# Fourth PV product of a slot issued directly behind the third, in an attention and mixture-of-experts kernel

### Which function is being tuned?

```python
qkv = target @ w_qkv
scores = jnp.einsum('bhqd,bhkd->bhqk', q, k) * (1.0 / np.sqrt(HD))
scores = scores * causal - (1.0 - causal) * NEG
attn = jax.nn.softmax(scores, axis=-1)
out = jnp.einsum('bhqk,bhkd->bhqd', attn, v)
...
x = x + _L0_attn_ref(_layernorm(x, axis=-1), ...)
x = x + _L0_ffn_ref(_layernorm(x, axis=-1), ...)
```

### Which lines change?

In SLOT the entry ("PVL", 3) moves from behind ("S", 4) to directly behind ("PVL", 2). On TensorE the order PVL 2, M, S 4, PVL 3, U 2 becomes PVL 2, PVL 3, M, S 4, U 2. The other engines have no part in PVL, and their order stays. The list DRAIN of the last step is the same as before.

```diff
 SLOT = [
-    ("S", 0), ("PVL", 1), ("S", 1), ("U", 0), ("x", 0), ("S", 2), ("U", 1), ("S", 3), ("x", 1), ("PVL", 2),
-    ("SEL", 0), ("M", 0), ("S", 4), ("PVL", 3), ("U", 2), ("OE", 0), ("x", 2), ("x", 3), ("S", 5), ("S", 6), ("U", 3),
+    ("S", 0), ("PVL", 1), ("S", 1), ("U", 0), ("x", 0), ("S", 2), ("U", 1), ("S", 3), ("x", 1), ("PVL", 2), ("PVL", 3),
+    ("SEL", 0), ("M", 0), ("S", 4), ("U", 2), ("OE", 0), ("x", 2), ("x", 3), ("S", 5), ("S", 6), ("U", 3),
     ("N", 0), ("S", 7), ("SEL", 1), ("S", 8), ("x", 4), ("U", 4), ("S", 9), ("PV", 0), ("U", 5), ("SEL", 2), ("x", 5),
     ("S", 10), ("SPLIT", 0), ("SEL", 3), ("x", 6),
 ]
```

### What does the profiler show before the change?

How to read it: one execution, slowest core, us unless ns; L and a number is a source line. 1 busy time by engine, 2 the same in 40 slices (tenths; PEclk the granted TensorE clock), 3 DMA queues, 4 the chain that set the end, 5 groups by cost and what they waited for, 6 DMA issues and landing times.

```text
span 662.4 us, 16934 instructions
## 1 busy us (share of the span) xinstructions
PE 514.6 (78%) x4293; PEld 339.0 (51%) x4326; DVE 497.0 (75%) x1552; ACT 347.1 (52%) x819; POOL 331.5 (50%) x491
## 2 busy tenths in 40 slices
PE   0238999889789789789788898822499999999930
PEld 0014445445345345345344354311399999999930
DVE  4537786988988988989989689475267777777736
ACT  2304766666566566576566566600155565656520
POOL 7102345343674674674574465754144545454543
PEclk9999999999999999999999899955599999999975
DMA  2343533333244244334348330372222222222138
GB/s 62 87 119 82 146 90 97 90 113 96 83 129 100 86 125 102 98 104 109 100 145 219 102 98 10 120 298 76 73 59 65 61 60 67 59 61 64 56 100 280
DMA packets 61936, 67.78 MB, mean 102 GB/s; under 512 B 8402, under 2 KB 52245, under 8 KB 59456
## 3 DMA queue, kind: packets, MB, share of 16 engines
q1 hardware_dynamic: 56128, 58.22, 31.4%
q0 software_dynamic: 4608, 8.47, 3.8%
q10 hardware_dynamic: 1152, 0.53, 0.3%
HBM read 44.63 MB, written 21.12 MB: 99 GB/s over the span
## 4 chain that ended last, share of the span: by engine, by line
PE 48%; DVE 24%; issue 12%; DMA 6%; POOL 5%; ACT 2%; SPq 1%; DVEq 1%; POOLq 0%; ACTq 0%
PE pU L950 10%; PE pS L960 9%; PE pO L802 7%; PE pU L832 6%; PE pS L818 5%; DVE nmax L1020 3%; PE pU L836 2%; PE pM L790 2%; POOL routed_rows L620 2%; DVE nmax L1025 2%; DVE z L1096 2%; DVE stats L1057 2%; PE pM L880 2%; DVE resid L1041 1%; PE pM L941 1%
## 5 line engine op out<-in xcount | busy, mean ns | idle before, releaser
L669 ACT ACTIVATE pr<-pS 128x512 f32<-128x512 f32 (+1 forms) x352 | 188.4, 559 | 98.1 <-PE pS L818 89.6
L832 PE MATMUL pU<-ks,qs 96*128 96x512 bf16 (+3 forms) x512 | 116.5, 308 | 32.2 <-DMA ks<-k_parts 17.8
L633 POOL DMA_INDIRECT result_rows<-yg,ydest x80 | 79.5, 994 | 91.6 <-ACT yg L748 78.8
L592 POOL TENSOR_SCALAR_AFFINE_SELECT pr<-pr 128x512 f32<-128x512 f32 x128 | 81.4, 640 | 77.8 <-ACT pr L669 77.2
L818 PE MATMUL pS<-qs,ks 128*128 128x256 bf16 (+3 forms) x480 | 106.0, 296 | 1.8 <-ACT pr L669 1.7
L1020 DVE TENSOR_REDUCE nmax<-pU 128x2 f32<-128x1024 f32 x64 | 78.3, 1223 | 35.4 <-PE pU L836 32.2
L802 PE MATMUL pO<-pr,va 128*9 128x512 f32 (+3 forms) x1024 | 93.1, 436 | 14.9 <-POOL pr L592 7.5
L832 PEld LDWEIGHTS pU<-ks,qs 96*128 96x128 bf16 x512 | 45.8, 100 | 91.7 <-issue 26.8
L620 POOL DMA_INDIRECT routed_rows<-rows,dest x64 | 63.9, 998 | 48.5 <-DVE res_row L1165 35.1
L960 PE MATMUL pS<-qs,xnT 128*128 x640 | 84.8, 275 | 0.1
L836 PE MATMUL pU<-maskneg,identb 128*128 128x256 bf16 (+1 forms) x320 | 82.4, 258 | 0.0
(11 more groups left out here) (163 smaller groups left out, 817.6 us busy)
## 6 DMA issues: line engine op xcount, KB each, us to landing
ks<-k_parts SPq DMA_DIRECT2D x48, 192.0 KB
qs<-q_parts SPq DMA_DIRECT2D x16, 384.0 KB
xg<-routed_rows SPq DMA_DIRECT2D x80, 65.0 KB, 1.8
w1s<-L_ffn_W SPq DMA_DIRECT2D x4, 1024.0 KB, 6.3
ks<-result_rows SPq DMA_DIRECT2D x8, 512.0 KB, 6.8
q_parts<-parts SPq DMA_DIRECT2D x16, 192.0 KB, 2.8
k_parts<-parts SPq DMA_DIRECT2D x16, 192.0 KB, 2.7
qs<-q_parts SPq DMA_DIRECT2D x16, 192.0 KB
```

What stands on the lines that cost most here:

```text
L592: pool.affine_select(out=diag, in_=diag, compare_op=ALU.is_ge, fill=0.0, base=0, pattern=[[0, G], [1, P]], channel_multiplier=-1).then_inc ...
L633: pool.indirect_dma_start(results[:, :], bass.IndirectOffsetOnAxis(ap=ydest[q][:, 0:1], axis=0), yg[q % 2][:, :], None, bounds_check=2 * B ...
L669: act.activation(prob_of[kb][:, h:h + nh, :], pS[:, (g + i) % 2, 0:nh * QN[kb]].rearrange("p (h q) -> p h q", h=nh), ACT.Exp, scale=SCALE) ...
L832: pe.matmul(dst, qs[0:MROW, p1, h, qt * P:(qt + 1) * P], ks[0:MROW, p1, h, 0:(qt + 1) * P], start=start, stop=False, skip_group_check=True)
```

### How fast was the old version?

| | before |
|---|---|
| time, median of 3 (lowest to highest) | 663.69 us (662.63 to 664.01) |
| the profiled execution | 664.13 us, span 662.4 us |
| PE busy | 514.6 us (78%) |
| DVE busy | 497.0 us (75%) |
| ACT busy | 347.1 us (52%) |
| POOL busy | 331.5 us (50%) |

### What did the forecast say?

The prediction took TensorE and VectorE taking turns to bound the attention stage where the change acts. Its sum was 663.7 less 2.5, giving 661.2 us, with a range of 657.8 to 664.4.

### Did it help?

The kernel now needs 0.51% less time.

The kernel went from 664.01 us (median of 15, 662.63 to 667.29) to 661.06 us (median of 15, 658.16 to 663.30): ratio 0.9949, 95% interval 0.9932 to 0.9966. By the medians the change saves 2.95 us. The ratio is not the quotient of the two medians; by it the saving is 3.4 us.

The account below looks back on a forecast made before the run.

Parts of the forecast that it names:

- the main cause it named: In slots where the turn waits for VectorE, the fourth PV product fills TensorE's idle time: 3.7 to 4.4 us on TensorE.
- such neighbours: In the slots without a wait, products of one kind standing together: perhaps a few hundredths of a microsecond each.
- Long ready: The moved product's operand, the last masked tile of the slot before, is normally there already; pO products waited for GpSimd 7 times.
- six tenths: Share of the waiting slots' gain counted, 2.5 us; part is lost where VectorE's reductions, not TensorE, decide the next step.
- The other slots: Slots without a wait: work only permuted, score and exponential 0.34 us later, ScalarE has room; no gain expected.
- the prediction's warning: In 18 or so slots without a wait, late turn and score hold up ScalarE, 0.2 us each beyond the gain: 665.3 us.

### Why was the prediction right?

It forecast 661.2 us and 661.06 us came; the main cause it named is the one that the runs show. That the two meet within 0.14 us is partly luck: the saving was 2.95 us by the medians and 3.4 by the ratio, and when the changed kernel was run again beside the kernel before, at 662.21 us there, it was 1.85 and 2.3.

**The cause: idle time is filled.** The turn of the maxima writes the shared PSUM tile pM and waits until VectorE has read it, for z in the second slot of each batch and for the residue of q or k in the fourth. The fourth PV product stood behind that wait though it needs neither pM nor VectorE. Ahead of it, it costs idle time, and the unit score follows the turn after 0.32 us instead of 0.75. With the product moved only in these two slots the kernel took 659.66 us against 662.21 (ratio 0.9947); moved only in the other two, 663.49 (1.0011, 0.9998 to 1.0025); moved past the score but left behind the turn, 662.64 (0.9996, 0.9978 to 1.0013). In that last kernel the unit score followed the turn after 0.66 us. So 0.34 of the 0.43 us need the place ahead of the turn, which is what the product took on the chain, and 0.09 us come from passing the score. The prediction had put such neighbours at a few hundredths of a microsecond. They count more than that: moved past the score alone, the product still brought 0.30 us a batch between 156 and 352 us, against 0.6 with the change, but this had been lost before, up to 0.7 us in the first batches. The Trainium skill, "TensorE: Matmul & The Clock Gate", section "Step-by-step: what each phase is for", says that matmuls keep program order and only weight loads are pulled ahead. The trace agrees: the product's mask was done at 282.52 us, and it still ran at 284.83, behind the turn. "Long ready", as the prediction had it, the mask was not here: it came 0.15 us ahead of the third product, which started at 282.67; but TensorE's waits for masks did not grow (7 times, 7.5 us before and 6.4 after). The mask on GpSimd before:

```profile
281.88 0.64 POOL L592 TENSOR_SCALAR_AFFINE_SELECT pr<-pr 128x512 f32<-128x512 f32 x1
```

**Its size.** The prediction took 0.34 us for each of 11 to 13 such slots, of which six tenths, 0.20 us, would last: 2.5 us. The trace has 0.43 us saved at the unit score by the timeline and 0.33 by the chain, and by the next slot 0.36 us left where the turn waits for z and 0.21 us where it waits for the residue, 0.6 us a batch with the first slot's 0.07. The share that lasts was thus right with the residue and too small with z: the 11 slots of the trace, 6 with z and 5 with the residue, make 3.2 us by these values (an estimate), 0.29 us a slot. The forecast was near all the same because some of this was lost again, as told below. What is lost after the residue is seen behind the unit score: the k product, which also writes pM, started 0.34 us behind it before and 0.49 after, most likely because it waits for the copy of the turned maxima out of pM, which starts 0.41 us behind the turn in both (284.42 to 284.83, 282.80 to 283.21).

**The other slots.** It expected nothing from them and got it, but for a reason that it had only half. It said that ScalarE has room for a score 0.34 us later. It does not have it everywhere: TensorE's waits for the exponential grew from 1.3 to 2.4 us between 100 and 440 us. In a slot of the early batches the exponential of the fifth score holds up the pair of scores behind it. Before, TensorE had, from the unit score to the next one:

```profile
115.27 0.39 PE L832 MATMUL pU<-ks,qs 96*128 96x256 bf16 x2
...
115.61 0.49 PE L818 MATMUL pS<-qs,ks 128*128 128x384 bf16 x2
115.93 0.38 PE L832 MATMUL pU<-ks,qs 96*128 96x512 bf16 x1
```

and after, with that exponential on ScalarE, which started at 115.09 us before:

```profile
115.15 0.38 PE L832 MATMUL pU<-ks,qs 96*128 96x256 bf16 x2
...
115.41 0.49 ACT L669 ACTIVATE pr<-pS 128x384 f32<-128x384 f32 x1
115.48 0.81 PE L818 MATMUL pS<-qs,ks 128*128 128x384 bf16 x2
...
116.12 0.38 PE L832 MATMUL pU<-ks,qs 96*128 96x512 bf16 x1
```

The first unit score comes 0.12 us earlier than before and the next 0.19 us later; 0.10 us of lateness the slot had brought with it. This is the path of the prediction's warning, that turn and score, each 0.34 us later, hold up ScalarE and through it the next scores. It cost about 0.1 us in single slots of the first batches, where 2.5 us over 18 slots, 0.14 us in each, would have been needed to cancel the gain. The price that the prediction put on it, 665.3 us, does not follow from its terms: 18 times 0.2 is 3.6 us, which gives 664.8 us with the gain of 2.5 taken off and 667.3 without. In the third slot of the later batches VectorE's reductions set the next step instead: in one such slot the unit score was 1.84 us earlier than before and the next, which waits for the maxima of VectorE in both kernels, 1.62, so 0.2 us gained was lost again.

**What it did not see.** In the profiled execution the kernel was 2.57 us ahead at 352 us and 1.31 at 389. In the seventh batch TensorE waits for the transfer of the maxima, behind loads of bank weights: 4.66 us instead of 3.84, of which 0.64 us of the lead went, and 0.6 us more in the slot behind, where TensorE ran at the lower clock from its first product on. A second piece went where the routed layer begins. TensorE took up its work there at 470.71 us instead of 472.51, 1.8 us ahead, but in the window of 476 to 478 us it was granted 0.50 of full speed and before 0.75; once both had the full clock it was 0.8 us ahead. The same eight products there (start us, us), before and after:

```profile
477.59 1.06 PE L960 MATMUL pS<-qs,xnT 128*128 x8
```

```profile
476.30 1.92 PE L960 MATMUL pS<-qs,xnT 128*128 x8
```

With the product moved in the two waiting slots alone the profiled execution was 3.2 us ahead of the kernel before where this work begins and 4.4 us ahead at the full clock, so this stretch can also add. These stretches move single executions and are not what makes the gain: with the four 1 MB loads of bank weights spread over four batches, which removes the first, all six executions with the change (659.6 to 661.7 us) were faster than the fastest of twelve without it (662.1 us).

### What carries over to other kernels?

Look in the timeline for the place where the bottleneck engine waits for another to leave a shared buffer, and for work just behind it in program order that needs neither. Moving that work ahead of the wait is worth what it took on the chain, less what the next step behind loses to other limits (here 0.43 us became 0.36 and 0.21). It is enough to move it in the slots that have the wait: this kept the whole gain (659.66 us against 662.21), and in the others the same move gained nothing (663.49) and delays what another engine needs next. Whether leaving it out there is worth anything, these runs do not tell apart.

### What did the runs show of the hardware?

Two PV products side by side cost TensorE less than apart. In the chain of waits of a slot without a wait, third and fourth PV product take 0.77 us side by side and 0.55 and 0.34 us apart. The unit score started 1.32 us after the third product before, and with the same instructions in the new order 1.20 us by the chain (245.74 to 246.94) and 1.11 us by the timeline (245.67 to 246.78). With the product moved past the score alone, the time from turn to unit score fell by 0.09 us (0.75 to 0.66). The change between the float32 PV products and the bf16 products around them is the likely cause; no run isolates it.

TensorE's granted clock around an idle stretch, of the kernel before (from:to, us, busy us of PE, PEld, DVE, ACT, POOL, clock, share of the DMA engines, GB/s):

```profile
366.00:367.00 1.00, 0.41 (x8) 0.21 (x9) 0.00 (x0) 0.24 (x1) 0.91 (x1) 1.00 0.54 206
...
368.00:369.00 1.00, 1.00 (x6) 0.45 (x4) 0.24 (x1) 0.38 (x1) 0.69 (x2) 0.50 0.62 173
```

and after:

```profile
361.00:362.00 1.00, 0.00 (x0) 0.00 (x0) 0.91 (x5) 0.00 (x0) 0.80 (x4) 1.00 0.56 209
...
363.00:364.00 1.00, 0.00 (x0) 0.00 (x0) 0.00 (x0) 0.00 (x0) 1.00 (x1) 0.50 0.49 175
```

TensorE was idle for 3.84 us up to 366.59 before and for 4.66 us up to 364.66 after. The lower of its levels, 1.2 GHz, came before only when it was at work again, between 367 and 368 us, and after while it still idled, between 362 and 363 us. So the first product behind the wait took 1.47 us after and 0.83 before. With the loads spread, this wait is gone and the clock stays at 1.00 from 358 to 374 us.

In the kernel before, the small transfer of maxima (12 KB) was issued at 357.30 us behind two loads of 1 MB, at 346.68 and 350.80 us, and TensorE could go on at 366.59. The Trainium skill, "DMA: Bandwidth & Descriptors", section "Queues, rings and completion order", says that each DMA engine consumes the descriptors of a ring in their order. That the wait went when the loads were spread agrees with it; how long a small transfer is held, no run here isolates.
